# Queries, keys and values of the later batches multiplied early and split on GpSimd, with the calls of every engine in a new order

**Trace summary.** How to read it: one execution, slowest core, us unless ns; L and a number is a source line. 1 busy time by engine, 2 the same in 40 slices (tenths; PEclk the granted TensorE clock), 3 DMA queues, 4 the chain that set the end, 5 groups by cost and what they waited for, 6 DMA issues and landing times.

```text
span 260.3 us, 5285 instructions; the slowest of 8 cores (254.1 to 260.3 us)
## 1 busy us (share of the span) xinstructions
PE 230.8 (89%) x2092; PEld 175.1 (67%) x2092; DVE 182.9 (70%) x432; ACT 113.2 (43%) x235; POOL 19.3 (7%) x44
## 2 busy tenths in 40 slices
PE   5989999999999799988887957989799799889891
PEld 2464888999999699854444535557466598659670
DVE  6858449776988968948387862788759831567845
ACT  6392520734250450445633753757746356402300
POOL 5000000000000000000100000100100150016011
PEclk9999999999999999999999997999979899999997
DMA  6999998896799999940499991000000000000101
GB/s 137 302 328 329 330 341 289 263 284 238 217 314 351 265 152 223 174 143 0 81 155 346 104 115 35 4 0 3 3 3 0 3 3 0 0 3 1 35 0 38
DMA packets 18010, 36.52 MB, mean 140 GB/s; under 512 B 1937, under 2 KB 13698, under 8 KB 15554
## 3 DMA queue, kind: packets, MB, share of 16 engines
q1 hardware_dynamic: 17834, 36.06, 52.9%
q10 hardware_dynamic: 152, 0.13, 0.2%
HBM read 33.03 MB, written 2.77 MB: 138 GB/s over the span
## 4 chain that ended last, share of the span: by engine, by line
PE 27%; DVE 17%; issue 5%; POOL 1%; ACT 0%; POOLq 0%; DVEq 0%
DVE s_neg_max L1290 7%; PE banks L1597 5%; PE banks L1682 3%; PE banks L137 3%; PE banks L1581 3%; PE banks L1528 3%; PE banks L1552 2%; PE banks L1715 2%; DVE s_q_t L1297 1%; PE banks L1705 1%; PE banks L1622 1%; PE banks L170 1%; PE banks L1608 1%; POOL s_y_inv L1126 1%; DVE s_q_t L1302 1%
## 5 line engine op out<-in xcount | busy, mean ns | idle before, releaser
L879 PEld LDWEIGHTS banks<-s_gate_sel,s_tw 128*128 128x128 f32 x416 | 48.2, 192 | 1.4 <-issue 1.0
L879 PE MATMUL banks<-s_gate_sel,s_tw 128*128 128x64 f32 x416 | 48.2, 273 | 0.0
L1179 ACT ACTIVATE s_prob<-banks 128x448 f32<-128x448 f32 x64 | 33.7, 543 | 28.0 <-PE banks L1581 27.4
L1290 DVE TENSOR_REDUCE s_neg_max<-banks 112x3 bf16<-112x1464 f32 (+1 forms) x24 | 36.3, 1512 | 9.3 <-PE banks L1552 9.2
L137 PE MATMUL banks<-zeros 128*128 128x512 bf16 x140 | 40.5, 398 | 1.7 <-DVE zeros L375 1.2
L698 DVE SCALAR_TENSOR_TENSOR s_m_dve<-s_tw,s_gate,s_m_dve 128x256 f32<-128x256 f32 x84 | 35.2, 477 | 1.5 <-PE banks L922 1.1
L801 ACT ACTIVATE s_act_t<-banks,s_bias 128x112 f32<-128x112 f32 x32 | 8.7, 355 | 52.2 <-PE banks L910 40.6
L137 PEld LDWEIGHTS banks<-zeros 128*128 128x128 bf16 x140 | 13.6, 102 | 18.0 <-issue 7.7
L1581 PE MATMUL banks<-s_q_t,s_k_t 112*128 112x112 bf16 x256 | 23.1, 218 | 0.0
L1581 PEld LDWEIGHTS banks<-s_q_t,s_k_t 112*128 112x128 bf16 x256 | 17.7, 100 | 7.6 <-issue 3.7
L717 DVE TENSOR_TENSOR s_m<-banks,s_base 128x512 f32<-128x512 f32 x26 | 17.8, 684 | 0.7 <-PE banks L879 0.7
(11 more groups left out here) (242 smaller groups left out, 323.1 us busy)
## 6 DMA issues: line engine op xcount, KB each, us to landing
s_tw<-in_tw SPq DMA_DIRECT2D x16, 1024.0 KB, 10.7
k_parts<-s_k_split SPq DMA_DIRECT2D x4, 564.0 KB, 9.1
s_k_t<-k_parts SPq DMA_DIRECT2D x4, 564.0 KB, 16.6
s_base<-in_w_t SPq DMA_DIRECT2D x16, 128.0 KB, 11.5
s_v<-in_ctx_v SPq DMA_DIRECT2D x4, 408.0 KB, 14.9
s_k_raw<-in_ctx_k SPq DMA_DIRECT2D x4, 376.0 KB, 9.8
s_k_t<-k_parts SPq DMA_DIRECT2D x4, 376.0 KB, 16.6
s_weights<-in_weights SPq DMA_DIRECT2D x1, 1024.0 KB, 12.4
```

The costliest lines, as they stand in the source:

```text
L879: last = nc.tensor.matmul(w.bank(n % RING)[:, u * B * ER:(u + 1) * B * ER], tile(u), sel, start=True, stop=True)
L1179: nc.scalar.activation(prob[t % 2][:, c, :], w.bank(SCORE + n % SRING, P, TILE), ACT.Exp, scale=DH ** -0.5).then_inc(S["exp_done"], 1)
L1290: nc.vector.tensor_reduce(neg_max[half][:, ROWS + first:ROWS + end, 0], w.banks[0:T, MAX:MAX + end - first, 0:NKEY], AX.X, ALU.max, negate ...
```

**Old kernel.**

| what | us |
|---|---|
| time, median of 3 runs (range) | 262.98 (261.98 to 263.68) |
| the profiled execution: its own time | 262.44 |
| its span on the slowest core (all cores) | 260.3 (254.1 to 260.3) |
| PE busy | 230.8 (89%) |
| DVE busy | 182.9 (70%) |
| ACT busy | 113.2 (43%) |
| POOL busy | 19.3 (7%) |

**Computes.**

```python
x = x + tanh(g_xattn[0]) * _L0_xattn_ref(_layernorm(x), ...)      # stage 1
x = x + tanh(g_ffn[0]) * _L0_ffn_ref(_layernorm(x), ...)          # stage 2
x = x + tanh(g_xattn[1]) * _L1_xattn_ref(_layernorm(x), ctx_2048, ...)   # stage 3: attention
x = x + tanh(g_ffn[1]) * _L1_ffn_ref(_layernorm(x), ...)          # stage 4: columns

def _L1_xattn_ref(x, context, w_qkv, w_proj, b_proj):             # 16 heads of 16
    qkv = (x @ w_qkv.T).reshape(B, N, 3, H, D).transpose(2, 0, 3, 1, 4)
    q, k, v = (qkv[0], qkv[1], qkv[2])
    k = jnp.concatenate([extra_k, k], axis=2)                     # 375 keys of the context, 112 own
    v = jnp.concatenate([extra_v, v], axis=2)
    attn = jax.nn.softmax(jnp.einsum('bhnd,bhmd->bhnm', q * scale, k), axis=-1)
    out = jnp.einsum('bhnm,bhmd->bhnd', attn, v)
    return out.transpose(0, 2, 1, 3).reshape(B, N, C) @ w_proj.T + b_proj

def _L1_ffn_ref(x, col_emb, gate_w1, ...):                        # 16 columns of 64
    similarity = jnp.einsum('bsd,cd->bsc', _l2norm(x), _l2norm(col_emb))
    gate_values = sigmoid(gelu(x @ gate_w1 + gate_b1) @ gate_w2 + gate_b2)
    logits = similarity + gate_values                             # the best column is kept
    cols = gelu(jnp.einsum('bsd,cdn->bscn', x, W_cols) + b_cols)
    ...
```

**Change tried.** The table of turns goes; each engine's calls of stages 3 and 4 are written out, in another order. Queries, keys and values of batches 2 and 3 are multiplied at the opening, and the raw queries and keys of batches 1 to 3 are copied from PSUM into a buffer that stage 4 uses later. Their split (`split_raw`) runs wholly on GpSimd, which reads that buffer. The warming multiplications of the opening go. On VectorE `column_squares`, which begins with a wait for all of the column weights (`dve.wait_ge(w.columns_in, N_COLUMNS)`), was called in the last batch and is now the first call, ahead of `evacuate_queries(0, 0)`. What SyncE issues is as before. The diff, cut to its core (of the written-out lists the openings):

```diff
 def prep(b):
 
-    return OUT if b == 1 else PREP
+    return (PREP, OUT, PREP, SCORE)[b]
+
+
+def value_bank(b):
+
+    return SCORE + 1 if b == 2 else TAIL
...
+def split_raw(w, eng, ops, b, raw):
+
+    S, qk, rest = w.S3, w.qk, w.rest
+    keys, queries = slice(H, 2 * H), slice(0, H)
+    if b == 1:
+        eng.wait_ge(S["raw_first"], 1)
+    else:
+        eng.wait_ge(S["raw_done"], b - 1)
+    eng.wait_ge(S["tr_ps"], 4 * b)
+    ops.tensor_copy(qk[:, :, 0, :], raw).then_inc(S["part1_done"], 1)
+    eng.wait_ge(S["part1_done"], b + 1)
+    ops.tensor_tensor(rest[:], raw, qk[:, :, 0, :], ALU.subtract).then_inc(S["rest_done"], 1)
+    eng.wait_ge(S["rest_done"], b + 1)
+    ops.tensor_copy(qk[:, :, 3, :], rest[:]).then_inc(S["part2_done"], 1)
+    eng.wait_ge(S["part2_done"], b)
+    ops.tensor_tensor(qk[:, keys, 4, :], rest[:, keys, :], qk[:, keys, 3, :], ALU.subtract)
+    ops.tensor_copy(qk[:, keys, 2:6:3, :], qk[:, keys, 0:1, :].broadcast_to([T, H, 2, DH]))
+    ops.tensor_copy(qk[:, keys, 1, :], qk[:, keys, 3, :]).then_inc(S["k_parts_done"], 1)
+    ops.tensor_tensor(qk[:, queries, 5, :], rest[:, queries, :], qk[:, queries, 3, :], ALU.subtract)
+    ops.tensor_copy(qk[:, queries, 1:5:3, :], qk[:, queries, 0:1, :].broadcast_to([T, H, 2, DH]))
+    ops.tensor_copy(qk[:, queries, 2, :], qk[:, queries, 3, :]).then_inc(S["q_parts_done"], 1)
 
...
+                add_bias(0)
+                add_bias(1)
+                parts_of(1)
+                exponents()
+                pad(2)
+                pad(3)
+                power(1)
+                add_bias(2)
+                add_bias(3)
+                parts_of(2)
+                parts_of(3)
+                power(2)
+                power(3)
+                residual(0)
+                residual(1)
+                power(4)
+                power(5)
+                power(6)
+                residual(2)
+                residual(3)
+                power(7)
+                power(8)
...
+                def keep_raw(b):
+                    act.wait_ge(S["qk_ps"], b + 1)
+                    nc.scalar.activation(raw(b), w.bank(prep(b), T).rearrange("t (g d) -> t g d", d=DH),
+                                         ACT.Copy).then_inc(S["raw_done"], 1)
+
+                def take_values(b):
+                    evacuate_values(w, act, b)
+
+                def gelu_table():
+                    nc.scalar.activation(w.table[:, 5:6], w.ident[:, 0:1], ACT.Gelu)
+
+                evacuate_keys(0, 0)
+                early_queries(2, 0)
+                early_queries(1, 0)
+                early_queries(2, 1)
+                evacuate_keys(0, 1)
+                early_queries(1, 1)
+                keep_raw(2)
+                take_values(1)
+                keep_raw(3)
+                take_values(2)
+                evacuate_keys(1, 0)
+                evacuate_keys(1, 1)
+                exp(0, 0)
+                exp(0, 1)
+                exp(0, 2)
+                exp(0, 3)
+                exp(0, 4)
+                later_queries(1, 2)
+                later_queries(1, 1)
+                exp(0, 5)
...
+                def keep_first_raw():
+                    dve.wait_ge(S["qk_ps"], 2)
+                    nc.vector.tensor_copy(raw(1), w.bank(prep(1), T).rearrange("t (g d) -> t g d", d=DH)).then_inc(S["raw_first"], 1)
+
+                column_squares()
+                evacuate_queries(0, 0)
                 prepare()
+                evacuate_queries(0, 1)
+                keep_first_raw()
+                maximum(0, 0)
+                maximum(0, 1)
+                maximum(0, 2)
+                place_maxima(0, 0)
+                maximum(0, 3)
+                evacuate_queries(1, 0)
+                maximum(0, 4)
+                evacuate_queries(1, 1)
+                maximum(0, 5)
+                place_maxima(0, 1)
                 column_vectors()
+                maximum(1, 0)
+                maximum(1, 1)
+                maximum(1, 2)
...
                 def query_key_half(b, kk):
-                    if kk == 0:
-                        pe.wait_ge(S["q_t_done"], 2 * b)
+                    if b == 2:
+                        pe.wait_ge(S["k_t_done"], 1)
+                    else:
+                        pe.wait_ge(S["q_t_done"], 2)
                     queries_keys(w, b, kk)
 
                 def tokens_values(b):
                     if b == 1:
                         pe.wait_ge(S["k_t_done"], 2)
-                    pe.wait_ge(S["added"], max(b - 3, 0))
+                    if b == 2:
+                        pe.wait_ge(S["q_t_done"], 1)
                     values(w, pe, b)
 
                 def turn_parts(b, n):
 
                     if n == 0:
                         pe.wait_ge(S["k_parts_done"], b + 1)
-                        pe.wait_ge(S["rest_done"], b + 1)
+                        if b == 0:
+                            pe.wait_ge(S["rest_done"], 1)
+                        if b == 1:
+                            pe.wait_ge(S["raw_done"], 2)
+                        if b > 1:
+                            pe.wait_ge(S["q_t_done"], 2 * b)
...
                     last.then_inc(S["max_ps"], 1)
-                    if b == 0 and unit < 3:
-                        w.keep_warm((4, 12, 6)[unit], SCORE + 1)
...
+                turn_parts(0, 0)
+                turn_parts(0, 2)
+                turn_parts(0, 1)
+                turn_parts(0, 3)
+                query_key_half(2, 0)
+                scores_by_query(0, 0)
+                query_key_half(2, 1)
+                tokens_values(1)
+                scores_by_query(0, 1)
+                query_key_half(3, 0)
+                query_key_half(3, 1)
+                scores_by_query(0, 2)
+                tokens_values(2)
+                turn_parts(1, 0)
+                turn_maxima(0, 0)
+                tokens_values(3)
+                scores_by_query(0, 3)
+                turn_parts(1, 1)
+                scores(0, 0)
+                scores(0, 1)
+                turn_parts(1, 2)
+                scores_by_query(0, 4)
+                scores(0, 2)
+                turn_parts(1, 3)
+                scores(0, 3)
+                scores(0, 4)
+                scores_by_query(0, 5)
+                scores(0, 5)
+                outputs(0, 0)
+                turn_maxima(0, 1)
+                scores(0, 6)
+                scores(0, 7)
+                scores_by_query(1, 0)
+                scores(0, 8)
+                turn_parts(2, 0)
+                scores(0, 9)
...
```

More of the change, by code:

```diff
@@ L1073, in stages3_and_4 @@
         N_WEIGHTS = 32
-        TURNS = range(-2, B - 1)
+        TURNS = range(1, B - 1)
         def parts_bank(b, n):
@@ L1111, in _, with parts_of, pad, add_bias @@
             def _(pool):
-                pool.wait_ge(S["q_t_done"], 2)
-                for b in range(K_EARLY, B):
+                def parts_of(b):
+                    split_raw(w, pool, nc.gpsimd, b, raw(b))
+                def pad(b):
                     pad_keys(w, k_t[b]).then_inc(S["keys_padded"], 1)
-                pool.wait_ge(S["bias_ready"], 1)
-                for b in range(B):
-                    pool.wait_ge(S["q_t_done"], 2 * b + 2)
+                def add_bias(b):
+                    pool.wait_ge(S["bias_ready"], 1)
@@ L1125, in power, with residual @@
                     pool.wait_ge(S4["radicand"], n)
                     nc.gpsimd.tensor_tensor(out, v, minus_half[0:v.shape[0], 0:v.shape[1]], ALU.pow).then_inc(S4["rooted"], 1)
-                def residuals(p):
+                def residual(b):
                     pool.wait_ge(S4["scaled"], 1)
[L1131 to L1144, removed]
+                    pool.wait_ge(S4["rows_tr"], b // 2 + 1)
@@ L1200, in softmax_tanh @@
                         .then_inc(S4["soft"], 1)
[L1202 to L1211, removed]
@@ L1243, in _ @@
[L1243 to L1250, removed]
-                evacuate_rows(0)
[L1252 to L1256, removed]
@@ new lines, in _ @@
+                later_queries(1, 2)
+                later_queries(1, 1)
+                exp(0, 5)
+                exp(0, 6)
+                exp(0, 7)
+                exp(0, 8)
+                evacuate_keys(2, 0)
+                exp(0, 9)
+                exp(0, 10)
+                evacuate_keys(2, 1)
+                exp(0, 11)
+                exp(0, 12)
+                exp(0, 13)
+                exp(0, 14)
+                exp(0, 15)
+                exp(1, 0)
+                exp(1, 1)
@@ new lines, in _ @@
+                exp(1, 2)
+                later_queries(2, 2)
+                exp(1, 3)
+                evacuate_o(0)
+                exp(1, 4)
+                take_values(3)
+                exp(1, 5)
+                later_queries(2, 1)
+                exp(1, 6)
+                evacuate_keys(3, 0)
+                exp(1, 7)
+                exp(1, 8)
+                evacuate_keys(3, 1)
+                exp(1, 9)
+                exp(1, 10)
```

(224 more changed lines are left out.)

263 lines of the change are left out of this document (82 added, 181 removed).

**Predicted.** The kernel was taken as near the limits of TensorE and VectorE through the attention, with the wait at its opening the largest term. 263.0 + 25.1 - 13.1 + 1.0 = 276.0 us, 80% range 267 to 284 us.

**Effect.** New time over old: 1.0503, so slower.

The kernel after took 275.62 us (median of 4 runs, 275.02 to 277.64), the kernel before beside it 262.48 us (261.04 to 263.68). The ratio is 1.0503, with a 95% interval from 1.0427 to 1.0578: 13.1 us slower, inside the range that was given.

The account below looks back on a forecast made before the run.

Parts of the forecast that it names:

- The wait: Opening of the attention: VectorE's squares wait for all thirteen column-weight transfers, so first queries' evacuation starts 25.1 us late, about 152.6 us.
- What comes back: Attention: splits, early multiplications and a TensorE stall give back 13.1 us, against 1 us for a new TensorE wait.
- Splits off VectorE: VectorE's chain: three splits leave, about 2.4 us each, less one copy of 0.7 us, 6.5 us together.
- The stop of TensorE with no releaser: TensorE at 154.8 us, while transfers ran: a 3.1 us stall that probably falls into the new wait.
- TensorE now waits for GpSimd's split of batch 1: TensorE, before it turns the maxima of batch 0: this new wait was counted as 1 us lost.
- The early multiplications of later queries and keys: TensorE: multiplications on the chain at 0.9 us a half now fill waits, some 3.6 us for four halves.
- the dropped warming products: TensorE's opening: twelve warming multiplications, 2.8 us, go, but they filled waits for the maxima and count for little.
- The reordering of the rest I count as nothing: The rest of the new order of calls: counted as 0 us, for want of a row.
- The strongest case for the other side: Column weights land some 10 us sooner, wait costs 15 us, 18 us come back: 260 us; faster by over 1%: 0.03.

**Why the prediction was right, and where it was not.**

**The wait, forecast at 25.1 us.** The new order makes the squares of the column embedding VectorE's first call, and they wait for all thirteen transfers of column weights. This is the main cause: over the cores the first evacuation of queries starts at 153.4 us in place of 128.4 us, 25.0 us late. With the squares and the two calls that depend on them late again the changed kernel took 254.2 us in place of 275.6 us, and with the squares alone put first the kernel before took 286.6 us beside its 263.8 us. With a semaphore of its own for the one transfer that the squares read, and which lands first, it took 263.3 us. That the forecast of 25.1 us meets the 25.0 us to a tenth is in part luck: it was read on the slowest core of before, and from the slowest core of before to that of after the start moved by 28.1 us (127.5 to 155.6 us), since that core opened the block 2.4 us later and its last transfer took 15.5 us where 14.6 us was read.

The Trainium skill, "DMA: Bandwidth & Descriptors", section "Why a DMA increments its semaphore by 16 and not by 1", says that only the full count means that all data has landed, and advises one semaphore for each transfer slot in flight. No run here shows data taken too early; what the runs show is what the sharing costs. With thirteen transfers on one semaphore the operand of the squares, landed 8.8 us after its issue, could be had only when the last had landed, some 14 us later, and a semaphore of its own made the kernel 12.3 us faster.

**What comes back, forecast at 13.1 us less 1 us.** The attention became 13.4 us shorter (87.3 to 73.9 us, medians over the cores), so the sum was near, but its terms were not all right, and errors in them offset each other (the three terms, 6.5, 3.6 and 3.1 us, add up to 13.2 us, not 13.1):

- Splits off VectorE were put at 6.5 us. Put back on VectorE, with the squares late, they cost 4.1 us of the kernel's time (258.3 for 254.2 us), but the two kernels differ in a stop of TensorE too, which stands only in the faster one. Where that stop was short, the attention took 71.6 to 72.0 us, and with the splits on VectorE 79.9 to 82.5 us. So with no such stop the splits are worth about 9 us, a part of which is the clock (it stayed up on the cores with 71.6 to 72.0 us and fell on the others). In after the wait swallows the stop, and the term was too small.
- The stop of TensorE with no releaser was put at 3.1 us, to fall into the wait. It does: behind the wait no gap of this kind above 0.2 us is left. But the 3.1 us are of the slowest core of before; in the attention of the seven others such a gap was at most 0.4 us, so it was no gain for them. With the squares late a stop stands on all eight, with 0.9 to 5.5 us, and takes up to 5 us of what the removed wait gives.
- The step "TensorE now waits for GpSimd's split of batch 1", at 1 us, missed. In the timeline of after the keys' parts of batch 1 are done on GpSimd at 162.2 us and TensorE turns them at 165.5 us, behind products of its own. That wait cost nothing.
- The early multiplications of later queries and keys were put at 3.6 us and the order as a whole at nothing. No run takes them apart. With the splits back on VectorE and the squares late, the attention still takes 80.8 us for 87.3 us before: 6.5 us are due to the early multiplications, the dropped warming products and the order together.
- The clock was left out. TensorE idles 25.8 us and its clock falls to the 1.2 GHz level, half of full speed: the windows of after (busy us of PE, PEld, DVE, ACT, POOL, then clock, DMA share, GB/s) are

```profile
141.00:157.30 16.30, 0.00 (x0) 0.03 (x1) 2.58 (x9) 0.87 (x2) 0.78 (x2) 0.50 1.04 194
157.30:163.00 5.70, 5.69 (x13) 2.48 (x14) 3.08 (x4) 2.77 (x5) 5.36 (x9) 0.51 0.36 44
163.00:170.00 7.00, 6.45 (x53) 3.84 (x52) 4.62 (x5) 3.69 (x6) 3.50 (x10) 1.00 0.00 0
```

  With zeros multiplied in the wait, three cores kept the clock and took some 2.5 us less for the attention (71.3 to 71.4 us for 73.9 us); the kernel's time did not move clear of the noise, since the last core's clock had fallen all the same. The clock also fell on every core of before somewhere in its attention, so not all of the 2.5 us is lost against before.

Put together, 6.5 us from the early products and the order, about 9 us from the splits (the clock that fell beside them included), less 2.5 us for the clock behind the wait, come near the 13.4 us.

**"The reordering of the rest I count as nothing".** This step failed: behind the last exponential after takes 43.2 to 46.4 us where all cores of before take 42.0 to 42.1 us. The timeline of after shows the new order of stage 4:

```profile
252.07 0.27 PE L1863 MATMUL banks<-s_ident,s_mask 112*16 112x112 bf16 x2
...
252.80 0.86 POOL L1166 TENSOR_TENSOR s_y_inv<-s_y_var,s_minus_half 112x2 f32<-112x2 f32 x1 [7.97 <-DVE s_y_var L1557]
253.62 0.72 POOL L1171 TENSOR_TENSOR x_res<-x_res,s_ln_b 112x256 f32<-112x256 f32 x1
253.78 0.57 DVE L80 TENSOR_TENSOR s_tmp<-s_y_inv 112x2 f32<-112x2 f32 x1 [0.29 <-POOL s_y_inv L1166]
...
254.39 0.65 DVE L81 SCALAR_TENSOR_TENSOR s_tmp<-s_tmp,s_y_var 112x2 f32<-112x2 f32 x1
...
256.99 0.37 DVE L1521 CAST s_mask_t<-banks 16x224 bf16<-16x224 f32 x1
257.42 0.36 PE L1873 MATMUL banks<-s_mask_t,s_col_of 16*128 16x224 bf16 x2 [1.86 <-DVE s_mask_t L1521]
```

The output arithmetic of the first batches (250.7 to 257.0 us) stands between the turned mask and its evacuation; in before it stood ahead of the gate's logits, where VectorE had time. TensorE runs dry for 1.86 us, where its longest wait around the mask was 0.7 to 0.8 us in before. What this costs depends on the clock. The windows behind that wait, first of a core of after that took 43.3 us for the rest, then of the one that took 46.4 us and ended last:

```profile
251.20:258.80 7.60, 7.55 (x37) 5.52 (x38) 4.82 (x14) 0.79 (x2) 0.12 (x1) 1.00 0.10 30
```

```profile
257.40:265.00 7.60, 7.58 (x23) 4.56 (x24) 3.38 (x9) 0.79 (x2) 0.00 (x0) 0.57 0.10 30
```

Both had the same wait, but only the second lost the clock, and finished 23 products where the first finished 37. It is so throughout: in the profiled executions of all kernels with the new order, the ten cores whose clock stayed at 1.00 behind this wait took 43.1 to 43.3 us for the rest, and the cores whose clock fell 44.7 to 46.7 us. So about 1.1 us of stage 4's growth are lost with the clock kept, and up to 3.3 us more go with the fallen clock. Exchanging the output arithmetic with the evacuation of the mask gained nothing (277.0 us), because the weighing of columns behind it then waited instead. That the place of the whole arithmetic makes TensorE run dry was read and not shown by a run; why the clock falls on some cores and not on others stays open.

Over the cores the sum came out at 25.0 - 13.4 + 3.4 = 15.0 us, and the medians of the times at 13.1 us, where 13.0 us was forecast. The main term and the direction are right for the reason given. The agreement to a tenth is luck: the splits gave more than was counted, the stop less on most cores, and the clock and stage 4 were left out. The strongest case for the other side, transfers that land 10 us sooner, did not come: the last of them took 10.2 to 16.1 us in the cores of after, and the slowest core had 15.5 us.

**What to carry to other kernels.**

When calls are reordered, read for every call that moves forward what its first wait asks for, and take the time of that event from the old trace: a call of 1 us that carries a wait for transfers holds back everything behind it on its engine, and soon every engine. Give an operand that is needed early its own semaphore, but better call nothing at the head of a stage that nothing there needs: with the semaphore the kernel took 263.3 us, with the late call 254.2 us. And a change that loses by such a wait may still be a gain: the same change with the squares and what hangs on them called later took 254.2 us where the kernel before took 263.8 us.

**What the runs showed of the hardware.**

**TensorE can stop in the middle of a call while transfers fill the DMA engines.** With the squares late this stop was 0.9 to 5.5 us on the eight cores, with no releaser, and it was short on the core whose DMA share was 0.42 in that stretch and long on one with 1.08. Busy DMA engines alone are not enough: a core with a share of 0.91 had only 1.2 us, and with the splits on VectorE no core had the stop, at shares of 0.88 to 1.16 from 152 to 156 us. It did not appear where the transfers were over. The cause of it stays open.

**The same wait can cost TensorE its clock on one core and not on another.** In stage 4 of after TensorE idled 1.86 us at the same place of its program on two cores; in the 7.6 us behind it the mean granted clock was 1.00 on one and 0.57 on the other, which fell to the 1.2 GHz level (0.50 from 260 to 265 us) and took 3.1 us longer to the end. The cause of the difference stays open.

**Tiny operations of VectorE are slow beside GpSimd's additions.** Three operations on 112x2 elements took 0.57, 0.65 and 0.65 us while GpSimd added 112x256 elements (0.72 us each); each of the three ended within 0.05 us of an instruction of GpSimd, and the same lines took 0.16 us elsewhere in the same trace. In before, the same stood at the lengths of the rows (0.67 and 0.65 us for the first two, at 235.6 and 236.4 us). The Trainium skill, "GPSIMD Engine Reference", section "Key points", says that GpSimd shares its SBUF interfaces with VectorE and contends with instructions that have two SBUF inputs; the trace agrees, for all three have two. The splits moved to GpSimd may therefore not be quite free either, but no run here separates that cost.
